# Node features loaded first in five chunks, set-up of the first sweep moved one stage earlier, factors loop written out

### What does this kernel compute?

```python
def _layernorm(x, axis=-1, eps=1e-05):
    m = jnp.mean(x, axis=axis, keepdims=True)
    v = jnp.var(x, axis=axis, keepdims=True)
    return (x - m) / jnp.sqrt(v + eps)
...
def _L0_gnn_ref(h, basis, w_comp, bias, src, dst, etype):
    wr = basis.reshape(in_dim, NUM_BASES, out_dim)
    weight = jnp.einsum('rb,ibo->iro', w_comp, wr)
    weight = weight.reshape(num_rels, in_dim, out_dim)
    t = jnp.einsum('nd,rdo->rno', h, weight)
    msg = t[etype, src]
    agg = jax.ops.segment_sum(msg, dst, num_segments=h.shape[0])
    return jax.nn.relu(agg + bias)
...
x = x + _L0_gnn_ref(_layernorm(x, axis=-1), L0_gnn_basis, L0_gnn_w_comp, L0_gnn_bias, src, dst, edge_type_8)
x = x + _L0_ffn_ref(_layernorm(x, axis=-1)[None], ...)[0]
x = x + _L1_gnn_ref(_layernorm(x, axis=-1), ..., src, dst, edge_type_16)
x = x + _L1_ffn_ref(_layernorm(x, axis=-1)[None], ...)[0]
```

### What does the change do?

x is loaded by five transfers, one for each group of 5 tiles, each with a semaphore of its own, issued at the very start and not after the edges; the stage `prepare` no longer waits for x, and each group of `factors` waits for its own chunk. The load of `w_comp` moves to another queue. GpSimd's set-up of the sweep (`sel`, `low`, `mv`, `half_neg`) and the clearing of all of `acc0` move from `factors` and `layer0` into `prepare`, and so do the first loads of indices for the gathers. The loop over the groups in `factors`, which ran its body once for two groups, is written out. `sel` and `low` get another place in `work`.

```diff
     m.bias0, at = carve(work, at, 256)
-    m.sel, at = carve(work, at, 2, P)
-    m.low, at = carve(work, at, NE0, NE0)
...
-    assert at <= WORK
+    m.sel, at = carve(work, at, 2, P)
+    m.low, at = carve(work, at, NE0, NE0)
+    assert at <= WORK and m.past_factors <= at - 2 * P - NE0 * NE0
...
-    in_x, in_src, in_edges, in_dstrow, in_comp = (sem("in_" + s) for s in ("x", "src", "edges", "dstrow", "comp"))
-    pads, pool_step, v_step, bc_ready, fl_ready = (
-        sem(s) for s in ("pads", "pool_step", "v_step", "bc_ready", "fl_ready"))
+    in_src, in_edges, in_dstrow = (sem("in_" + s) for s in ("src", "edges", "dstrow"))
+    pads, pool_step, v_step, bc_ready, fl_ready, laid = (
+        sem(s) for s in ("pads", "pool_step", "v_step", "bc_ready", "fl_ready", "laid"))
...
             sp.dma_start(m.src[:, :], io["src"]).then_inc(in_src, 16)
-            sp.wait_ge(in_x, 32)
+            sp.dma_start(m.comp_rep, io["w_comp"].rearrange("(o r) b -> o r b", o=1).broadcast_to(
+                [P // R8, R8, NBASE])).then_inc(m.in_comp, 16)
             sp.wait_ge(in_src, 16)
+            m.sweep0.start_sync(sp)
 
         @block.scalar
         def _(act):
-            act.wait_ge(in_edges, 32)
-            act.dma_start(m.x[:, 0:NB - 1, :], io["x"][0:(NB - 1) * P, :].rearrange("(b p) d -> p b d", p=P)
-                          ).then_inc(in_x, 16)
+            for g in range(NG - 1):
+                act.dma_start(m.x[:, g * GB:(g + 1) * GB, :], io["x"][g * GN:(g + 1) * GN, :].rearrange(
+                    "(b p) d -> p b d", p=P)).then_inc(m.in_x[g], 16)
+            act.dma_start(m.x[:, (NG - 1) * GB:NB - 1, :], io["x"][(NG - 1) * GN:(NB - 1) * P, :].rearrange(
+                "(b p) d -> p b d", p=P)).then_inc(m.in_x[NG - 1], 16)
             act.wait_ge(pads, 1)
-            act.dma_start(m.x[0:NTAIL, NB - 1, :], io["x"][(NB - 1) * P:N, :]).then_inc(in_x, 16)
-            act.dma_start(m.comp_rep, io["w_comp"].rearrange("(o r) b -> o r b", o=1).broadcast_to(
-                [P // R8, R8, NBASE])).then_inc(in_comp, 16)
+            act.dma_start(m.x[0:NTAIL, NB - 1, :], io["x"][(NB - 1) * P:N, :]).then_inc(m.in_x[NG - 1], 16)
 
         @block.gpsimd
         def _(g):
+            g.memset(m.x[:, NB - 1, :], 0.0).then_inc(pads, 1)
             g.memset(m.ident[:, :], 0.0).then_inc(pool_step, 1)
             g.memset(m.ones[:, :], 1.0).then_inc(pool_step, 1)
-            g.memset(m.x[:, NB - 1, :], 0.0).then_inc(pads, 1)
             g.iota(m.iota[:, :], pattern=[[1, P]], base=0, channel_multiplier=0,
                    allow_small_or_imprecise_dtypes=True).then_inc(pool_step, 1)
...
@@ -291,6 +293,21 @@
 
             g.iota(limit.rearrange("p (i t) -> p i t", t=UNR), pattern=[[P, NIT], [0, UNR]], base=-P,
                    channel_multiplier=0, allow_small_or_imprecise_dtypes=True).then_inc(pool_step, 1)
+            sel = m.sel[0:NE0, :, :].rearrange("e q c -> e (q c)")
+            g.memset(m.half_neg[:, :], -0.5).then_inc(laid, 1)
+            g.memset(m.sel[0:NE0, :, :], 1.0).then_inc(laid, 1)
+            g.memset(m.low, 1.0).then_inc(laid, 1)
+            g.memset(m.mv[:, :, :], 1.0).then_inc(laid, 1)
+            g.wait_ge(laid, 4)
+            g.affine_select(out=sel, in_=sel, compare_op=ALU.is_ge, fill=0.0, base=0, pattern=[[1, 2 * P]],
+                            channel_multiplier=-64).then_inc(laid, 1)
+            g.affine_select(out=m.low, in_=m.low, compare_op=ALU.is_gt, fill=0.0, base=0,
+                            pattern=[[1, NE0], [-1, NE0]], channel_multiplier=0).then_inc(laid, 1)
+            g.wait_ge(laid, 6)
+            g.affine_select(out=sel, in_=sel, compare_op=ALU.is_ge, fill=0.0, base=63, pattern=[[-1, 2 * P]],
+                            channel_multiplier=64).then_inc(laid, 1)
+            for k in range(R8):
+                g.memset(m.acc0[:, k, :], 0.0).then_inc(laid, 1)
 
         @block.vector
         def _(v):
...
 
         @block.tensor
...
@@ -363,30 +379,28 @@
     def sem(name):
         return ctx.enter_context(nc.semaphore("g_" + name))
 
-    stat, varied, rooted, normed, turned, evacuated, used, made, stored, cmat, cleared = (sem(s) for s in (
-        "stat", "varied", "rooted", "normed", "turned", "evacuated", "used", "made", "stored", "cmat", "cleared"))
+    stat, varied, rooted, normed, turned, evacuated, used, made, stored, cmat = (sem(s) for s in (
+        "stat", "varied", "rooted", "normed", "turned", "evacuated", "used", "made", "stored", "cmat"))
     cd = m.cmat[:, :]
     BANKS = (0, 1, 0, 1, 7)
 
     def groups(eng, step, finish):
 
-        step(0, 0, True)
-        step(1, 1, True)
-        with eng.Fori(1, NG // 2) as k:
-            step(k * 2, 0, False)
-            step(k * 2 + 1, 1, False)
-        step(NG - 1, 0, False)
+        for g in range(NG):
+            step(g, g % 2, g < 2)
         finish(0)
     with nc.Block() as block:
         @block.vector
         def _(v):
 
+            v.wait_ge(m.in_comp, 16)
             v.tensor_copy(cd.rearrange("p (k b) -> p k b", b=NBASE),
                           m.comp_rep.rearrange("p (o b) -> p o b", o=1).broadcast_to([P, 16, NBASE])
                           ).then_inc(cmat, 1)
             measured, root, slot_free = Level(v, "g_measured", GB), Level(v, "g_root", 1), Level(v, "g_slot_free", 1)
 
             def statistics(g, s):
+                v.wait_ge(m.in_x[g], 32 if g == NG - 1 else 16)
                 for j in range(GB):
                     v.bn_stats(m.stats0[:, s, j, :], m.x[:, one(g * GB + j), :]).then_inc(stat, 1)
                 v.wait_ge(stat, measured.reg)
@@ -473,20 +487,16 @@
 
         @block.gpsimd
         def _(gp):
-            gp.memset(m.half_neg[:, :], -0.5).then_inc(cleared, 1)
             gp.wait_ge(cmat, 1)
             gp.affine_select(out=cd, in_=cd, compare_op=ALU.is_ge, fill=0.0, base=0,
                              pattern=[[-R8, 16], [0, NBASE]], channel_multiplier=1).then_inc(cmat, 1)
             gp.wait_ge(cmat, 2)
             gp.affine_select(out=cd, in_=cd, compare_op=ALU.is_ge, fill=0.0, base=R8 - 1,
                              pattern=[[R8, 16], [0, NBASE]], channel_multiplier=-1).then_inc(cmat, 1)
-            gp.wait_ge(cleared, 1)
             for g in range(NG):
                 gp.wait_ge(varied, g + 1)
                 gp.tensor_tensor(m.rstd0[:, g % 2, :], m.mv0[:, g % 2, :, 1], m.half_neg[:, 0:1].broadcast_to([P, GB]),
                                  ALU.pow).then_inc(rooted, 1)
-                rows = slice(g * R8 // NG, (g + 1) * R8 // NG)
-                gp.memset(m.acc0[:, rows, :], 0.0).then_inc(cleared, 1)
 
         @block.sync
         def _(sp):
@@ -782,7 +792,7 @@
         sem(s) for s in ("loaded", "setup", "copied", "agg_half", "x_agg", "x_mix", "st_step", "varied", "rooted", "norm1", "norm2",
                          "turned1", "turned2", "in_tT", "in_hT", "logit_task", "l1_task", "a1_done", "l2_task",
                          "a2_done", "g_step", "exped", "wt_task", "wt_done", "spread", "weighted", "l3_task", "stored"))
-    s = Sweep(nc, ctx, m, io, 0)
+    s = m.sweep0
 
     AG, TR, L1A, L1B, L2, L3 = 2, 3, 4, 5, 6, 7
     GSTEPS = 14
@@ -805,7 +815,6 @@
     with nc.Block() as block:
         @block.sync
         def _(sp):
...
-            s.start_sync(sp)
             for dst, src in loads:
                 sp.dma_start(dst, src).then_inc(loaded, 16)
             s.walk_sync(sp)
@@ -825,19 +834,7 @@
         @block.gpsimd
         def _(g):
 
-            g.memset(m.sel[0:NE0, :, :], 1.0).then_inc(setup, 1)
-            sel = m.sel[0:NE0, :, :].rearrange("e q c -> e (q c)")
-            g.memset(m.low, 1.0).then_inc(setup, 1)
             g.memset(m.w5, 1.0).then_inc(setup, 1)
-            g.memset(m.mv[:, :, :], 1.0).then_inc(setup, 1)
-            g.wait_ge(setup, 4)
-            g.affine_select(out=sel, in_=sel, compare_op=ALU.is_ge, fill=0.0, base=0, pattern=[[1, 2 * P]],
-                            channel_multiplier=-64).then_inc(setup, 1)
-            g.affine_select(out=m.low, in_=m.low, compare_op=ALU.is_gt, fill=0.0, base=0,
-                            pattern=[[1, NE0], [-1, NE0]], channel_multiplier=0).then_inc(setup, 1)
-            g.wait_ge(setup, 6)
-            g.affine_select(out=sel, in_=sel, compare_op=ALU.is_ge, fill=0.0, base=63, pattern=[[-1, 2 * P]],
-                            channel_multiplier=64).then_inc(setup, 1)
             s.start_gather(g)
             s.walk_gather(g)
             has_var = Level(g, "f_has_var", 1)
@@ -865,7 +862,7 @@
             s.start_sums(pe)
             s.walk_sums(pe)
             pe.wait_ge(loaded, 16 * len(loads))
-            pe.wait_ge(setup, 7)
+            pe.wait_ge(setup, 1)
             (gates, wt, half, agfree, n1, n2, t2free, tt, l2free, l1free, l3free, wgt, a1, lgfree) = (
                 Level(pe, "f_" + n, k) for n, k in (
                     ("gates", GSTEPS), ("wt", 1), ("half", 1), ("agfree", 1), ("n1", 1), ("n2", 1),
```

(8 more changed lines are left out.)

### What does the profiler show before the change?

The page is one execution under the profiler, slowest core; times in us unless marked ns, Lnnn a source line. Parts: engine busy times, 40 slices in busy tenths (PEclk is TensorE's granted clock), DMA queues, the critical chain, the costliest instruction groups (busy, mean ns, idle before and its releaser), DMA issues. The chain is left out here.

```text
span 1595.7 us, 26826 instructions
## 1 busy us (share of the span) xinstructions
PE 1311.7 (82%) x8266; PEld 1096.4 (69%) x8267; DVE 579.0 (36%) x2024; ACT 327.6 (21%) x945; POOL 891.1 (56%) x922
## 2 busy tenths in 40 slices
PE   3567898888889888299999999999999309999970
PEld 2545676666667766189999999999998305666750
DVE  7433445545555454222443444433433200110102
ACT  1200222222222223300122222222223102112110
POOL 5577777777777750277777777777750140000005
PEclk9955989989999999656799999999999759999995
DMA  3421222222222210333333333333351620011005
GB/s 101 119 53 51 51 54 55 57 56 56 56 56 53 56 45 14 119 94 100 97 97 102 100 102 102 102 101 100 99 178 33 222 90 27 27 43 36 27 33 154
DMA packets 90354, 124.45 MB, mean 78 GB/s; under 512 B 32182, under 2 KB 68920, under 8 KB 90166
## 3 DMA queue, kind: packets, MB, share of 16 engines
q0 software_dynamic: 34144, 83.53, 18.5%
q1 hardware_dynamic: 52864, 36.97, 7.7%
q10 hardware_dynamic: 3286, 3.20, 0.6%
HBM read 103.52 MB, written 19.70 MB: 77 GB/s over the span
## 5 line engine op out<-in xcount | busy, mean ns | idle before, releaser
L558 POOL DMA_INDIRECT region<-h_table,src_now x392 | 387.0, 987 | 122.8 <-issue 114.5
L558 POOL DMA_INDIRECT work<-g_table,src_now x392 | 385.8, 984 | 118.7 <-issue 113.9
L592 PE MATMUL ps<-region 128*128 128x48 f32 x1568 | 218.9, 296 | 31.5 <-DVE region L663 24.9
L585 PE MATMUL ps<-work 128*128 128x128 f32 x784 | 160.4, 327 | 100.0 <-DMA work<-g_table,src_now 78.0
L592 PEld LDWEIGHTS ps<-region 128*128 128x128 f32 x1568 | 208.7, 213 | 40.5 <-DVE region L663 25.3
L585 PEld LDWEIGHTS ps<-work 128*128 128x128 f32 x784 | 117.4, 211 | 142.6 <-DMA work<-g_table,src_now 100.9
L686 DVE TENSOR_TENSOR region<-region,ps 128x128 f32 x392 | 113.0, 288 | 229.9 <-PE ps L585 176.4
L1779 POOL DMA_INDIRECT work<-slots_out,work x25 | 24.6, 985 | 257.8 <-PEq L1773 250.5
L878 PE MATMUL ps<-work 128*128 128x256 f32 x400 | 125.1, 470 | 2.5 <-ACT work L995 2.5
L1687 PE MATMUL ps<-hT,region 128*128 128x512 f32 x256 | 113.1, 601 | 1.4 <-DVE hT L1735 1.4
L878 PEld LDWEIGHTS ps<-work 128*128 128x128 f32 x400 | 92.1, 242 | 18.1 <-issue 3.0
(11 more groups left out here) (219 smaller groups left out, 1827.9 us busy)
## 6 DMA issues: line engine op xcount, KB each, us to landing
region<-in_Wd SPq DMA_DIRECT2D x8, 1024.0 KB, 11.9
work<-g_table,src_now POOLq DMA_INDIRECT x392, 2.5
region<-h_table,src_now POOLq DMA_INDIRECT x392, 2.8
slots_in<-region SPq DMA_DIRECT2D x1, 4096.0 KB, 16.6
work<-slots_in SPq DMA_DIRECT2D x8, 512.0 KB, 4.7
slots_out<-work SPq DMA_DIRECT2D x8, 512.0 KB, 3.2
h_table<-work SPq DMA_DIRECT2D x25, 128.0 KB
x<-in_x ACTq DMA_DIRECT2D x1, 3072.0 KB
```

The lines of the kernel that those rows point to most:

```text
L558: g.indirect_dma_start(self.ring[:, j, :], None, self.table, bass.IndirectOffsetOnAxis(ap=self.m.src_now[:, j:j + 1], axis=0)).then_inc(se ...
L585: mm = pe.matmul(m.ps[:, k % 2, (j % SG) * P:(j % SG + 1) * P], self.ring[:, j, :], m.hot0[:, j % (2 * SG), :], start=True, stop=True)
L592: pe.matmul(m.ps[:, k % 2, c * GWIN:(c + 1) * GWIN], self.ring[:, j, c * P:(c + 1) * P], m.hot1[:, j, :], start=(j % SG == 0), stop=(j % S ...
```

### How long did it take before?

| | |
|---|---|
| time, median of 3 | 1601.19 us (1598.26 to 1602.93) |
| profiled execution | 1597.39 us, span 1595.7 us |
| PE busy | 1311.7 us (82%) |
| POOL busy | 891.1 us (56%) |
| DVE busy | 579.0 us (36%) |
| ACT busy | 327.6 us (21%) |
| 0 to 19 us (prepare) | DVE busy 9.21, POOL busy 1.97, DMA at 212 GB/s |
| 19 to 34 us (factors) | PE busy 3.71, DVE busy 13.78, POOL busy 12.52 |
| 34 to 62 us (factors) | PE busy 27.33, DVE busy 17.46, POOL busy 16.48 |
| 80 to 600 us (mostly layer0) | PE busy 437.96, POOL busy 393.83 |

### What did the forecast say?

The prediction took GpSimd's nearly unbroken gathers, hence the moment of the first, to set layer 0's end. Preparing +10, factors -4.3 and set-up -1.5 gave +4.2, say +5 us: 1606 us, range 1600 to 1614.

### Faster or slower?

Slower: a run takes 0.7% more time than it did.

| | before | after |
|---|---|---|
| time, median of 6 | 1600.04 us (1595.98 to 1602.93) | 1611.84 us (1601.69 to 1615.74) |
| span of the profiled execution | 1595.7 us | 1600.0 us |

The ratio is 1.007, 95% interval 1.004 to 1.010: slower by 0.7%, 12 us.

What follows compares the result with a forecast made beforehand.

Steps and rivals of the forecast that it cites:

- That the first gather sets the time: Layer 0: GpSimd issues gathers almost without pause, so the change is worth what it does to the first gather, at 68.28 us.
- The 505 us put on them: Layer 0: the stage ends about 505 us after its first gather, from 385.8 us busy and 118.7 us idle on GpSimd.
- The preparing stage: Stage `prepare`, ending at 18.9 us before: bounded by GpSimd at 26.8 us earliest; likeliest 10 us later, up to 17.
- VectorE's waits for single memsets: Stage `prepare`: casts and tensor_scalars each waiting for a memset put the end at 29 to 36 us.
- The factors stage without the memsets: Stage `factors`: second group's normalising starts 3.1 us earlier, the first's a bit over 1 us; about 4.3 us gained.
- That TensorE's pace stays: Stage `factors`: TensorE's pace behind the normalising is unchanged, and the written-out loop gives nothing.
- The prediction's sum of +5 us: Whole kernel: +10 - 4.3 - 1.5 = +4.2 us, called +5 for the tail of the port waits.
- The set-up that left the path: Layer 0: GpSimd's set-up before the first gather leaves the path, a gain of 1.5 us.

### Why was the prediction right in direction, and where it missed?

The prediction put the time at 1606 us, slower than before, in a range of 1600 to 1614; it came out at 1611.84 us against 1600.04 us before. Time is lost in the preparing stage and partly won back behind it, as forecast. But the preparing stage lost about twice what was forecast, by a wait that the prediction had too short, and TensorE's pace, put down as unchanged, was not the same in all executions.

**The main cause.** The clearing of the accumulator, moved into the preparing stage, kept VectorE's first cast waiting for 22 us: 22.32 us for a cast that took 0.43 us in the kernel before, ending 0.3 us behind the last of eight memsets that GpSimd ran back to back from 4.15 to 25.95 us. The 11.4 us of VectorE's chain behind the cast then ran after the memsets and not beside them, and the stage ended at 38.0 us and not at 18.9. With the clearing alone put back where it was the stage ended at 17.0 us and the kernel took 1598.49 us, ratio to before 0.9981 (0.9964 to 0.9997), where the changed one run beside it took 1611.68 us, and the kernel before 1601.19 us.

**That the first gather sets the time: right in kind.** GpSimd's gathers were as dense as before (386.0 us busy, 119.0 idle). The 505 us put on them leave out GpSimd's other instructions in the stage: from the first to the last gather of layer 0 the five profiles (the kernel before, the changed one twice, the one with the clearing put back and one with a wait put between the memsets) took 515.9 to 519.1 us. That changes nothing in the sum, as it is the same before and after. Behind it lies a scatter that no experiment here explains: from the last gather to the end they took 1009 to 1016 us, without order by kernel.

**The preparing stage: right that it gets longer, wrong in how VectorE waits.** The step was: the stage is bounded by GpSimd, which has its set-up and eight rows to clear and ends at 26.8 us; VectorE's waits for single memsets add 2 us, so the stage ends 10 us later, at most 17. GpSimd's part was well sized: it ended at 25.95 us. But the sum took the two engines as overlapping. It let VectorE in at the end of each memset; in the trace VectorE did not get in at any of seven such ends. The stage got 19.1 us longer, beyond the upper bound given. With a wait put between the memsets, so that none was pending when the one before ended, the cast took 2.70 us, no instruction of VectorE took more than 3.02 us, and the stage ended at 29.0 us: what the prediction had described is the behaviour of that kernel, and its 10 us are what it shows. The Trainium skill, in "SBUF — State Buffer", section "SBUF: two separate sides", has the port that VectorE and GpSimd share as a lock held for a whole instruction, with the other side fully blocked; by this rule the trace agrees for one memset (a cast of 2.70 us beside one of 2.8 us). The row of eight shows more: VectorE got in at none of the ends where GpSimd had the next memset ready, and at the first end when it had not.

**The factors stage without the memsets: right.** The second group's waits were to give 4.3 us. At the same TensorE pace the stage took 41.8 us against 45.8 us, 4.0 us less, and with the clearing put back 45.6 us.

**That TensorE's pace stays: wrong in one of two profiles.** In one profile of the changed kernel a tile passed in 0.62 us, in the other in 1.17 us as before; the stage took 30.8 and 41.8 us. In the first, 1601.69 us and the lowest of its six, the first gather comes only 3.0 us later than before, in the other, 1618.86 us and the highest of its seven, 14.0 us: 11 of the 17 us between them. The prediction's sum of +5 us is near the first by accident, since it lacks both the 9 us more in the preparing stage and the 11 us less in factors. That the measured time stayed within the range owes something to luck too: the stage alone went past its upper bound, and 14.0 us on 1600.04 is the range's upper end. How often the fast pace comes is not known: the timed executions carry no trace.

**The set-up that left the path: somewhat too large.** 1.5 us was forecast; the time from the start of layer 0's stage to its first gather fell from 3.61 to 2.47 us, 1.1 us, since a memset of 0.10 us stayed and the issue before the first gather took 2.37 us, where it took 2.08.

In sum, at the slower pace: 19.1 - 4.0 - 1.1 = +14.0 us at the first gather; at the faster one 19.1 - 15.0 - 1.1 = +3.0 us. The measured medians, 10.5 and 11.8 us over before, lie between.

### What carries over to other kernels?

A row of long GpSimd memsets, issued back to back where VectorE has casts or tensor_scalars, is to be priced as if VectorE stood still for the whole row, not for one of them; and a stage that ends with both engines is then their sum, not their maximum. Where such work has to be done, put it beside work of VectorE that does not wait. In the kernel before, five bn_stats beside a memset of 5.62 us took what they took beside none:

```profile
27.26 1.72 DVE L391 BATCH_NORM_STATS2 work<-x 128x6 f32<-128x256 f32 x5
```

Here the clearing was better left in the factors stage (1598.49 us). The other way is a semaphore wait between the pieces: it made the row of memsets 1.6 us longer and let the stage end 9 us earlier, though the median fell by only 4.2 us, and the intervals of the two kernels' ratios overlap. And when one profile lies at the edge of the times of its own kernel, take a second before reading a gain out of it.

### What did the runs show of the hardware that was not expected?

Back-to-back GpSimd memsets did not let VectorE in between them: a cast waited for eight of them, which started 2.72 us apart, and with a wait on a semaphore between them for one. By the records, which are rough on GpSimd, each memset of the changed kernel began 0.05 us before the one ahead of it ended, and with the wait 0.06 us after; that so short a gap was enough is what the pair of runs shows.

TensorE kept its slower pace under unbroken work. In the kernel before it was busy all the time from 54 to 58 us (columns: stretch, its length, busy time and count of TensorE's matmuls, of its weight loads, of VectorE, ScalarE and GpSimd, granted clock, DMA share, GB/s), and the same stretch of the changed kernel's profile at the faster pace, below it, has less busy time but half again as many matmuls:

```profile
54.00:58.00 4.00, 4.00 (x22) 4.00 (x21) 0.00 (x0) 2.02 (x7) 0.00 (x0) 1.00 0.00 0
```

```profile
54.00:58.00 4.00, 3.18 (x32) 3.07 (x30) 3.82 (x17) 2.82 (x10) 1.36 (x1) 1.00 0.38 113
```

The column of the granted clock stands at 1.00 in both and does not tell them apart; the durations do: the last 24 matmuls took 5.22 us in one and 2.79 us in the other, a factor of 1.9, close to the ratio of the two levels, 1.2 and 2.4 GHz. In four of the five profiles, one of each kernel that ran, those 24 matmuls took 5.22 us each time and the whole factors stage ran at the slower level, over 23 us of matmuls almost without a pause; in the fifth, the other one of the changed kernel, the matmuls became shorter from 50.3 us on, 2 us after the second group's transposes began at 48.1 us. The Trainium skill, in "TensorE: Matmul & The Clock Gate", section "What's actually happening", has the lower clock as the default that activity releases; by this rule the four slow stages should have risen too, and the measurement differs. What decides it stays open: two executions of the same program, with TensorE's instructions equal to 0.01 us up to that point, went both ways.
